# An audio tower block on one core: the loop over steps replaced by a written-out order of calls for each engine

### What is the reference?

```python
# 1: windows of 3 tokens, linear, relu: 375 -> 373 tokens
h = relu(einsum('btf,of->bto', windows(x, 3), W_tok) + bias)
# 2: causal attention with a distance slope, on the layer-normed rows
a = layernorm(h)
s = einsum('bid,de,bje->bij', a, W_qk, a) / sqrt(128) + 0.5 * (j - i)   # -inf where j > i
h = h + softmax(s) @ (a @ W_v.T + b_v)
# 3: 16 experts, each takes the 46 tokens of a sequence that like it best
y = layernorm(h)
affinity = softmax(y @ gate, axis=-1).transpose(0, 2, 1)
gating, index = top_k(affinity, 46)
x_in = y[index]                                   # gather, per sequence and expert
e = gelu(x_in @ w1 + b1) @ w2 + b2
out = zeros().at[index].add(gating * e)           # scatter-add
return h + out
```

### What does the change do?

The functions that issue the operations stay, and so do the operations. The loop over steps is replaced on every engine by a plain list of calls in an order of its own, with the waits for PSUM banks (`bank_free`) written between them as the new order needs them. Two waits on DVE's own results are added in `row_sums` and `row_sums2`; `rsqrt` and `top_k` now take a range of their steps. GpSimd keeps its order of scatters.

The cut diff shows the PE loop that goes, then three pieces of the PE list that comes (first unit, its second layer, last routing), then DVE.

On PE, the first layer of unit 0 stands behind `project_q(17)` (before: the step of `project_q(14)`); units 8 to 10 stand between batch 23 and batches 24 and later; the batches end beside units 18 to 21 (before: beside unit 17), and the affinities of the last group are transposed beside unit 22.

```diff
-            def step(j):
-                transpose_probs(j - 24, 0)
-                transpose_probs(j - 24, 1)
-                ffn1(j - 37, 0)
-                project_q(j - 23)
-                ffn1(j - 37, 1)
-                transpose_affinity(group_at(j - 26))
-                project_v(j - 24)
-                transpose_tables(group_at(j - 30))
-                ffn2(j - 38, 1)
-                scores(j - 23, 0)
-                scores(j - 23, 1)
-                sum_values(j - 24)
-                convolve(j - 20)
-                gather(j - 35, 0)
-                gather(j - 35, 1)
-                transpose_xn(j - 22)
-                ffn2(j - 37, 0)
...
+            project_q(17)
+            pe.wait_ge(xgT_copied[0], 1)
+            gather(1, 0)
...
+            sum_values(16)
+            pe.wait_ge(xgT_copied[0], 2)
+            ffn1(0, 0)
+            pe.wait_ge(xgT_copied[1], 3)
+            ffn1(0, 1)
...
+            ffn2(0, 0)
+            pe.wait_ge(relu_done, 21)
+            convolve(21)
...
+            ffn2(22, 1)
+            pe.wait_ge(y_ready[1], 23)
+            ffn2(22, 0)
+            pe.wait_ge(y_ready[0], 23)
+            ffn2(23, 0)
+            pe.wait_ge(y_ready[0], 24)
+            ffn2(23, 1)
+            pe.wait_ge(q_copied, 32)
+            transpose_tables(3)
+            pe.wait_ge(u_copied[1], 24)
+            gather(24, 1)
...
+                if b >= 2:
+                    dve.wait_ge(x_stats, b - 1)
...
-            def top_k(g, n):
+            def top_k(g, first, last):
...
+                for n in range(first, last):
...
```

More of the change, by code:

```diff
@@ new lines, in _ @@
+            next_x(7)
+            store_rows(0)
+            next_x(8)
+            store_rows(1)
+            next_x(9)
+            store_rows(2)
+            next_x(10)
+            store_rows(3)
+            next_x(11)
+            store_rows(4)
+            next_x(12)
+            store_rows(5)
+            next_x(13)
+            store_rows(6)
+            next_x(14)
+            store_rows(7)
+            next_x(15)
+            store_rows(8)
+            next_x(16)
+            store_rows(9)
@@ new lines, in _ @@
+            next_x(17)
+            store_rows(10)
+            next_x(18)
+            next_x(19)
+            store_rows(11)
+            store_slots(0)
+            store_rows(12)
+            load_tables(0)
+            load_chosen(0)
+            load_chosen(1)
+            next_x(20)
+            load_chosen(2)
+            load_chosen(3)
+            store_rows(13)
+            next_x(21)
+            store_rows(14)
+            load_chosen(4)
+            next_x(22)
+            store_rows(15)
@@ new lines, in _ @@
+            next_x(23)
+            load_chosen(5)
+            store_rows(16)
+            load_chosen(6)
+            next_x(24)
+            store_rows(17)
+            load_chosen(7)
+            next_x(25)
+            store_rows(18)
+            next_x(26)
+            store_slots(1)
+            load_tables(1)
+            load_chosen(8)
+            store_rows(19)
+            load_chosen(9)
+            store_rows(20)
+            load_chosen(10)
+            load_chosen(11)
+            store_rows(21)
@@ new lines, in _ @@
+            load_chosen(12)
+            store_rows(22)
+            load_chosen(13)
+            store_rows(23)
+            load_chosen(14)
+            load_chosen(15)
+            next_x(27)
+            next_x(28)
+            next_x(29)
+            next_x(30)
+            store_rows(24)
+            next_x(31)
+            store_slots(2)
+            load_tables(2)
+            load_chosen(16)
+            load_chosen(17)
+            store_rows(25)
+            load_chosen(18)
+            load_chosen(19)
@@ L322, in _ @@
+            load_chosen(30)
+            load_chosen(31)
             for half in range(2):
@@ L361, in scatter @@
                         .then_inc(scattered[half][tt], 16)
[L363 to L368, removed]
+            scatter(0, 0)
+            scatter(0, 1)
+            scatter(1, 0)
+            scatter(1, 1)
+            scatter(2, 0)
+            scatter(2, 1)
+            scatter(3, 0)
+            scatter(3, 1)
+            scatter(4, 0)
+            scatter(4, 1)
+            scatter(5, 0)
+            scatter(5, 1)
+            scatter(6, 0)
+            scatter(6, 1)
+            scatter(7, 0)
+            scatter(7, 1)
+            scatter(8, 0)
+            scatter(8, 1)
+            scatter(9, 0)
+            scatter(9, 1)
+            scatter(10, 0)
+            scatter(10, 1)
+            scatter(11, 0)
+            scatter(11, 1)
+            scatter(12, 0)
+            scatter(12, 1)
+            scatter(13, 0)
+            scatter(13, 1)
+            scatter(14, 0)
+            scatter(14, 1)
+            scatter(15, 0)
+            scatter(15, 1)
+            scatter(16, 0)
+            scatter(16, 1)
+            scatter(17, 0)
+            scatter(17, 1)
+            scatter(18, 0)
+            scatter(18, 1)
+            scatter(19, 0)
+            scatter(19, 1)
+            scatter(20, 0)
+            scatter(20, 1)
+            scatter(21, 0)
+            scatter(21, 1)
+            scatter(22, 0)
+            scatter(22, 1)
+            scatter(23, 0)
+            scatter(23, 1)
+            scatter(24, 0)
+            scatter(24, 1)
+            scatter(25, 0)
+            scatter(25, 1)
+            scatter(26, 0)
+            scatter(26, 1)
+            scatter(27, 0)
+            scatter(27, 1)
+            scatter(28, 0)
+            scatter(28, 1)
+            scatter(29, 0)
+            scatter(29, 1)
+            scatter(30, 0)
+            scatter(30, 1)
+            scatter(31, 0)
+            scatter(31, 1)
         @block.tensor
@@ L608, in _ @@
-            for j in STEPS:
-                step(j)
+            convolve(0)
+            pe.wait_ge(relu_done, 1)
+            convolve(1)
+            pe.wait_ge(relu_done, 2)
+            convolve(2)
+            transpose_xn(0)
+            pe.wait_ge(relu_done, 3)
+            convolve(3)
+            project_v(0)
+            pe.wait_ge(xnT_copied, 1)
+            project_q(0)
+            pe.wait_ge(relu_done, 4)
+            convolve(4)
+            scores(0, 0)
+            pe.wait_ge(q_copied, 1)
@@ L768, in _ @@
-            for j in STEPS:
-                step(j)
+            relu(0)
+            relu(1)
+            normalise(0)
+            relu(2)
+            copy_xnT(0)
+            normalise(1)
+            relu(3)
+            copy_v(0)
+            copy_q(0)
+            normalise(2)
+            relu(4)
+            copy_xnT(1)
+            exponents(0, 0)
+            exponents(0, 1)
+            copy_v(1)
+            copy_probs(0, 0)
+            copy_probs(0, 1)
+            copy_q(1)
+            copy_xnT(2)
@@ new lines, in _ @@
+            exponents(1, 0)
+            exponents(1, 1)
+            relu(5)
+            copy_v(2)
+            copy_probs(1, 0)
+            copy_probs(1, 1)
+            copy_q(2)
+            normalise(3)
+            copy_xnT(3)
+            exponents(2, 0)
+            exponents(2, 1)
+            relu(6)
+            copy_v(3)
+            copy_probs(2, 0)
+            copy_probs(2, 1)
+            copy_q(3)
+            normalise(4)
+            exponents(3, 0)
+            copy_xnT(4)
@@ new lines, in _ @@
+            exponents(3, 1)
+            relu(7)
+            copy_v(4)
+            copy_probs(3, 0)
+            copy_probs(3, 1)
+            copy_q(4)
+            normalise(5)
+            exponents(4, 0)
+            copy_xnT(5)
+            exponents(4, 1)
+            relu(8)
+            copy_v(5)
+            copy_probs(4, 0)
+            copy_probs(4, 1)
+            copy_q(5)
+            normalise(6)
+            exponents(5, 0)
+            copy_xnT(6)
+            exponents(5, 1)
@@ new lines, in _ @@
+            relu(9)
+            copy_v(6)
+            copy_probs(5, 0)
+            copy_probs(5, 1)
+            copy_q(6)
+            normalise(7)
+            exponents(6, 0)
+            copy_xnT(7)
+            exponents(6, 1)
+            relu(10)
+            copy_v(7)
+            copy_probs(6, 0)
+            copy_probs(6, 1)
+            copy_q(7)
+            normalise(8)
+            exponents(7, 0)
+            copy_xnT(8)
+            exponents(7, 1)
+            relu(11)
+            copy_v(8)
@@ new lines, in _ @@
+            copy_q(8)
+            copy_probs(7, 0)
+            copy_probs(7, 1)
+            exponents(8, 0)
+            exponents(8, 1)
+            normalise(9)
+            copy_probs(8, 1)
+            copy_probs(8, 0)
+            relu(12)
+            copy_xnT(9)
+            copy_q(9)
+            relu(13)
+            copy_v(9)
+            normalise(10)
+            exponents(9, 0)
+            copy_xnT(10)
+            exponents(9, 1)
+            copy_probs(9, 0)
+            copy_v(10)
@@ new lines, in _ @@
+            relu(15)
```

(422 more changed lines are left out.)

2035 lines of the change are left out of this document (1847 added, 188 removed).

### What did one profiled run look like?

One profiled execution on the slowest core, in us unless ns is written; L12 is line 12 of the kernel. 1 busy time (PEld: TensorE's weight loads), 2 busy tenths in 40 slices (PEclk: granted clock), 3 DMA queues, 4 the chain that ended last, 5 costly groups with the idle time before them and its releaser, 6 DMA issues.

```text
span 593.2 us, 10905 instructions
## 1 busy us (share of the span) xinstructions
PE 490.9 (83%) x3134; PEld 437.6 (74%) x3134; DVE 375.8 (63%) x1652; ACT 333.4 (56%) x838; POOL 301.5 (51%) x203
## 2 busy tenths in 40 slices
PE   4899998899999999999999999999675676663300
PEld 4688897688999999999999998898664676652200
DVE  5677789976667997767779976779942223221100
ACT  1666665546677767666676778876443443433200
POOL 2000000000266666766667666677766676777775
PEclk9999999989999999999999999999889778986555
DMA  6112111052244436444444464445364434333332
GB/s 222 41 52 54 41 43 37 7 166 57 58 82 78 68 29 147 82 78 78 89 76 61 52 128 76 71 69 91 30 130 62 55 52 56 33 32 29 34 29 25
DMA packets 64219, 40.08 MB, mean 68 GB/s; under 512 B 7244, under 2 KB 63906, under 8 KB 63906
## 3 DMA queue, kind: packets, MB, share of 16 engines
q0 software_dynamic: 26624, 12.07, 22.2%
q1 hardware_dynamic: 37537, 27.33, 16.8%
HBM read 20.93 MB, written 18.45 MB: 66 GB/s over the span
## 4 chain that ended last, share of the span: by engine, by line
PE 58%; POOL 14%; issue 10%; DMA 8%; DVE 6%; ACT 1%; SPq 1%; POOLq 1%; ACTq 0%; DVEq 0%
POOL out L357 14%; PE bank L546 13%; PE bank L417 8%; PE bank L505 7%; DMA out<-y,tab_idx 7%; PE bank L476 6%; PE bank L460 4%; PE bank L583 4%; PE bank L564 4%; PE bank L446 4%; PE bank L492 3%; PE bank L386 3%; PE bank L433 2%; DMA w_sb<-in_L_ffn_w 1%; POOLq L250 1%
## 5 line engine op out<-in xcount | busy, mean ns | idle before, releaser
L357 POOL DMA_INDIRECT out<-y,tab_idx x192 | 298.2, 1553 | 280.2 <-issue 202.9
L546 PE MATMUL bank<-pick,xn 128*128 128x184 f32 x768 | 135.3, 335 | 8.0 <-DVE pick L1110 8.0
L546 PEld LDWEIGHTS bank<-pick,xn 128*128 128x128 f32 x768 | 130.0, 203 | 8.6 <-DVE pick L1110 8.6
L739 ACT ACTIVATE y<-bank,tab_gate 128x128 f32<-128x128 f32 (+1 forms) x192 | 56.2, 363 | 74.6 <-DMA out<-y,tab_idx 72.1
L1119 DVE SCALAR_TENSOR_TENSOR gelu_in<-u_sq,u 128x368 f32<-128x368 f32 x64 | 34.5, 540 | 82.0 <-ACT u_sq L720 82.0
L386 PE MATMUL bank<-bias_rows,chooser 96*128 96x384 bf16 (+1 forms) x128 | 45.0, 351 | 49.4 <-ACT y L739 47.4
L417 PE MATMUL bank<-w_tok_sb,xT 128*128 128x128 f32 x576 | 71.1, 279 | 0.0
L417 PEld LDWEIGHTS bank<-w_tok_sb,xT 128*128 128x128 f32 x576 | 70.3, 196 | 1.0 <-issue 0.2
L701 ACT ACTIVATE xgT<-bank 128x368 f32<-128x368 f32 x64 | 29.9, 478 | 69.0 <-PE bank L546 69.0
L1110 DVE TENSOR_SCALAR pick<-chosen,token_of_row 128x736 f32<-128x736 f32 x96 | 54.0, 618 | 13.0 <-DMA chosen<-slots_scratch 13.0
L583 PE MATMUL bank<-w_sb,hidT 128*128 128x128 f32 (+1 forms) x384 | 58.8, 294 | 0.0
(11 more groups left out here) (106 smaller groups left out, 681.5 us busy)
## 6 DMA issues: line engine op xcount, KB each, us to landing
chosen<-slots_scratch SPq DMA_DIRECT2D x32, 368.0 KB, 4.0
xT<-in_x SPq DMA_DIRECT2D x32, 187.5 KB, 3.3
out<-h SPq DMA_DIRECT2D x32, 128.0 KB
out<-y,tab_idx POOLq DMA_INDIRECT x192, 3.3
w_sb<-in_L_ffn_w SPq DMA_DIRECT2D x2, 1024.0 KB, 6.4
out<-h SPq DMA_DIRECT2D x32, 58.5 KB
slots_scratch<-slots SPq DMA_DIRECT2D x4, 69.0 KB, 2.6
w_tok_sb<-in_L_tok_weight SPq DMA_DIRECT2D x1, 192.0 KB, 2.5
```

The lines of the kernel that those rows point to most:

```text
L357: pool.indirect_dma_start(out=out_rows, out_offset=bass.IndirectOffsetOnAxis(ap=tab_idx[group % 2][0:n, tt, expert:expert + 1], axis=0), i ...
L546: last = mm(ps_f[part][:, i * QUAD * CAP:(i + 1) * QUAD * CAP].rearrange("p (e s) -> p e s", e=QUAD), xn2[:, n // PAIRS % XN2_GROUPS, n % ...
L739: last = A(y[half][f % 2][0:n, tt, :], ps_y[0:n, tt * P:(tt + 1) * P], ACT.Copy, scale=tab_gate[group % 2][0:n, tt, expert:expert + 1])
```

### How fast was the old version?

| what | us |
|---|---|
| time, median of 3 (lowest, highest) | 598.32 (597.24, 601.37) |
| profiled execution, its own time | 594.97 |
| span of its instructions | 593.2 |
| PE busy | 490.9 (83%) |
| DVE busy | 375.8 (63%) |
| ACT busy | 333.4 (56%) |
| POOL busy | 301.5 (51%), of it the scatters 298.2 |
| mean granted PE clock | 0.925 of full |

### Did it help?

Run time went up by 2.4%.

The written-out order takes 612.44 us (median of 4 runs, 610.84 to 613.22) against 598.16 us before (median of 4 runs): 1.0238 times the time, 95% interval 1.0206 to 1.0271. The profiled execution has a span of 609.0 us (before 593.2).

A forecast was written before the change was run, and what follows sets the result against it. The matmul engine bounds the kernel until the last routing, then GpSimd's scatters. First scatter 180 us, plus 381, 4, 6.7 and 6 us, gives a 578 us span, 581 as executed; predicted 580 us, range 563 to 594.

The forecast's parts named there:

- The frame of the sum: Whole kernel: first scatter about 180 us, then 381 us, 4 us, 6.7 us and 6 us of gaps: span 578 us.
- First step that failed: Ahead of the first scatter: about three more batches, 3 x 7.86 = 24 us, 3 us won back; start about 180 us.
- Second step that failed: Scatters' stretch: nearly without gaps, 63 times 6.05 is 381 us in place of about 424, plus 6 us at group boundaries.
- the gaps around the last routing: GpSimd before the change: scatters starved there; two experts' results put ahead of the scatters before that routing should help.
- the 6.8 us a step: Scatters before the change: 6.8 us for each of 63 steps from one expert's scatters to the next.
- an execution's time: Whole executions exceeded the span by 2 to 5 us, so the 578 us span becomes 581 us.
- the last expert's own scatters: End of the scatters: 4 us, added after the 381 us stretch and before the 6.7 us to the end.
- The strongest way to the other side: Last routing: batches 24 to 31 bunched late, eight units wait, 20 us gap, blocked queues: about 603 us; slower by over 1%: 0.11.
- the forecast's own 37 us of gain in the stretch: Scatters' stretch: 381 us plus an estimated 6 us of gaps, in place of about 424 us.

### Why was the prediction wrong?

The forecast was 580 us, faster by 3%; the kernel got slower, 612.4 us against 598.2.

**The main cause: the first scatter starts 30.8 us later, and the scatters' stretch gives back only 15.0 us.** The stretch is the time from the first expert's scatters to those of the last, 63 steps. With the old loop kept and only the experts' calls moved four steps back, so that the first scatter started at 192.2 us, the kernel took 625.6 us: a late first unit by itself costs 29 us. With the loop's order kept for about the first eleven units (of two experts each) and the written-out order behind it, the kernel took 598.0 us, level with before (ratio 0.9976 to 1.0043). The loss is made ahead of unit 12, where the written-out order has won 15.6 us in 24 steps (6.51 in place of 7.16 us each) against its later start of 30.8.

**The frame of the sum was right:** start of the scatters, plus 63 steps, plus a tail that doesn't change (6.7 us from the last start to the end, before and after). For the kernel before it was also right that the matmul engine set the pace of the early experts (7.16 us a step; a batch with a unit of two experts takes 14.24), and the scatters that of the late ones.

**First step that failed: the later start was priced at three batches of 7.86 us, 24 us, of which 3 us were to be won back.** That gave 180 us for the first scatter; measured 189.6. Batches ahead of the first routing take 8.17 us each, and the group's affinities come 13.4 us later. Its top-k takes 6.4 us longer, with more other vector work between its steps. Then four batches in place of two are worked off before the first unit's first layer is out, 16.8 us more. Only the 5.8 us from there to the first scatter were won back, so that three batches more cost 30.8 us, and not 21. This is 9.6 us of the miss.

**Second step that failed: the stretch was priced at 63 steps of 6.05 us, 381 us, and 6 us of gaps.** It measured 409.0 us, 22 us more than the two together, at 6.49 us a step. The 6.05 us came from rows late in the kernel, where the loads of chosen tokens (the lists from which the units' one-hot matrices are made) are over. While they run, some scatters land later (up to 6.3 us, median 3.3), and the next expert's scatter waits for that landing. With the loads of units 2 and up cut from 368 KB to 2.9 KB the same order took 597.1 us, with a stretch of 393.9 us: 15 us of the 22. The other 7 us were not isolated, but 4.4 us more than six times 6.05 lie in that run's first six steps, where two scatters still wait for their results. The Trainium skill, "DMA: Bandwidth & Descriptors", section "SWDGE vs HWDGE vs iDMA", says that DMAs issued by GpSimd and those whose descriptors are made in hardware go into different queues of the same engines, which take turns between them. The runs agree as far as they go: with less load on the hardware-fed queue, GpSimd waited 28.0 us in place of 51.0 for scatters to land on the other. The same page of the Trainium skill, section "Anatomy of one DMA — SWDGE (gpsimd) path", puts a fixed 2.0 us or so on each DMA issued by GpSimd, mostly the receipt of the last write; no run here splits the 3.3 us of a scatter-add in this way.

**A reading behind it failed too: the gaps around the last routing were taken for starved scatters, which a new order could feed.** In the kernel before, the results of experts 38 to 51 (of 0 to 63) lay ready 13 to 19 us ahead; what the long steps held (up to 8.1 us) was waits for landings. With the short loads in the old order these 14 steps took 6.15 us on average in place of 6.62, and that kernel took 586.5 us in place of 596.4. Earlier results would not have shortened them: they lay ready as it was.

**Two small slips carry no weight:** the 6.8 us a step of the kernel before came from dividing the time to the very last scatter by 63; to the last expert's first it is 6.73 us. And an execution's time is 1.8 us above its own span (610.84 and 609.0 us), not 2 to 5.

**Together:** 9.6 us and 22.0 us, less 0.3 us in the last expert's own scatters (3.7 us, forecast 4), are the 31.3 us between the sum of the forecast's terms (577.7 us before rounding) and the measured span (609.0 us).

**The strongest way to the other side was named wrongly.** The forecast saw it in the batches bunched late, and in eight units left waiting for the last routing. The last slots did come 42 us later (471.1 against 429.5 us). But the written-out order's last 39 steps are as long as the loop's (6.48 and 6.47 us), and in the old loop with the experts four steps later the last routing came 24 us earlier while the kernel got 29 us slower. In these orders the last routing does not set the end. Late results can cost the time, though: with the experts' calls of the written-out order moved forward by up to 16 us between unmoved batches, the third group's slots came 25.6 us later (375.9 us), the scatters behind them waited for results, 11 steps took 91.6 us in place of 71.6, and the kernel took 629.5 us.

**A simple check was missed.** Each batch put ahead of the first scatter costs about 8 us at once (7.86 us in the trace before, 8.4 us in the old loop with experts four steps later). What it can win is the excess of the early step over the step that the scatters really hold, 7.16 less 6.49 us, over the experts that it relieves. At these prices, as an estimate, 30.8 us need 46 early experts; before, only about 34 experts ran at the slow step. Even with the forecast's own 37 us of gain in the stretch (387 us in place of 424), a start 31 us later would have left 6 us.

### What carries over to other kernels?

When a serial tail resource (here the scatters) needs work made by a full engine, price a reordering by two numbers: when that resource's first work starts, and the mean step from there. Take the step from a stretch that has the same transfers beside it, not from the quiet end of the trace. A denser stream bought with a later start is worth it only if the steps saved, times their number, exceed the delay.

### What did the runs show that was not expected?

Loads that no one waited long for slowed another queue: 30 loads of 368 KB, each landed in about 3.8 us and waited for by the vector engine for 3.0 us in all, cost some 15 us (612.4 to 597.1 us) by delaying scatters; in the old order 9.9 us (596.4 to 586.5 us). A sum of waits did not tell the price: in the old order GpSimd's waits for landings fell by 45 us for those 9.9. And this order of calls bore little shifting: the same calls with the experts' up to 16 us earlier in each list left the matmul engine idle 16 us more in 300 us and cost 17 us.
